# Another order for the lead-in of a gated cross-attention kernel: queries ahead of most keys, masks and two stacks issued later

## The edit

In batch 0, x and the weights of Q are loaded beside the first context block, Q is projected between the first and the second key block, and the layernorm's steps move ahead with it. ScalarE issues the four first mask loads behind the first context transposes instead of at the start. GpSimd fills the constant rows of the stacks of groups 2 and 3 after the T step of group 0 instead of at the start. ScalarE, not VectorE, moves the values of batch 0 out of PSUM, and their bias is added by a matmul of one row. SyncE loads the stacks of groups 2 and 3 after the fifth second score of group 0 instead of behind the stores of the upper half's Q.

```diff
     if b == 0:
-        jobs = []
-        for kb in blocks:
-            jobs += [("cT", 0, kb), ("cT", 1, kb), ("k", 0, kb)]
-        jobs += [("xT", 0, 0), ("xT", 1, 0), ("q", 0, 0)] + masks + [("k", 1, kb) for kb in blocks] + [("q", 1, 0)]
+        near = [[("cT", 0, kb), ("cT", 1, kb), ("k", 0, kb)] for kb in blocks]
+        jobs = near[0] + near[1][:2] + [("xT", 0, 0), ("xT", 1, 0), ("q", 0, 0)] + near[1][2:] + near[2] + near[3]
+        jobs += masks + [("k", 1, kb) for kb in blocks] + [("q", 1, 0)]
...
-    after = {("k", 0, 2): [("LN", 0)], ("k", 0, 3): [("XN", 0), ("M", 0, 0), ("M", 0, 1)],
-             ("q", 0, 0): [("F",)] + [("M", 0, n) for n in FIRST_MASKS[2:]]}
+    after = {("cT", 1, 0): [("LN", 0)], ("k", 0, 0): [("XN", 0)], ("k", 0, 2): [("M", 0, 0), ("M", 0, 1)],
+             ("k", 0, 3): [("F",)] + [("M", 0, n) for n in FIRST_MASKS[2:]]}
...
-                        if b == 0 and kind == "q":
-                            load_stack(0, 2)
-                            load_stack(0, 3)
...
-                        if kind == "q":
+                        if j == FIRST[-1]:
                             load_near(FIRST.index(j))
...
+                load_x(0)
                 load_block(0, 0)
                 sp.dma_start(wk_s[:, :, :], wk.rearrange("(c p) d -> p c d", p=P)).then_inc(k_weights_in, 16)
...
+                sp.dma_start(wq_s[:, :, :], wq.rearrange("(c p) d -> p c d", p=P)).then_inc(q_weights_in, 16)
...
                 for kb in (1, 2, 3):
                     load_block(0, kb)
-                load_x(0)
...
+                    elif step == ("S", 0, 1, 0):
+
+                        sp.wait_ge(scored, UNIT[step] + 1)
+                        load_stack(0, 2)
+                        load_stack(0, 3)
...
+                constant_rows(0)
+                ones_beside(0)
+                constant_rows(1)
...
+                    elif step == ("T", 0):
+                        constant_rows(2)
+                        constant_rows(3)
...
+                    elif kind == "v":
+                        act.wait_ge(vals_ready, 2)
+                        for t in range(matmul_pieces(kind, i, kb)):
+                            r = keys_in(i + t)
+                            last = nc.scalar.activation(vals[0:r, 0, i + t, 0:H * VW].rearrange("p (h c) -> p h c", h=H)[:, :, 0:DH],
+                                                        ps[0:r, bank, t * D:(t + 1) * D].rearrange("p (h c) -> p h c", h=H), ACT.Copy)
+                        last.then_inc(job_act, 1)
...
+                        if step[1] == 0:
+                            load_first_masks()
                         act.wait_ge(var_ready, step[1] + 1)
...
-                                                    start=c == 0, stop=c == DC - 1)
+                                                    start=c == 0, stop=c == DC - 1 and b > 0)
+                        if b == 0:
+                            pe.wait_ge(consts_ready, 3)
+                            last = nc.tensor.matmul(ps[0:r, bank, piece * D:(piece + 1) * D], w["bo"][0:1, 0:r], bv_s[0:1, :], start=False, stop=True)
```

More of the change, by code:

```diff
@@ L228 @@
     for _j, (_kind, _i, _kb) in enumerate(JOBS[_b]):
-        by = BY_ACT if _kind in ("cT", "xT", "row", "w") or (_kind in ("k", "q") and (_b, _i) != (0, 0)) else BY_DVE
+        by = BY_ACT if _kind in ("cT", "xT", "row", "w") or (_kind, _b) == ("v", 0) or (_kind in ("k", "q") and (_b, _i) != (0, 0)) else BY_DVE
         by[(_b, _j)] = len(by)
@@ L547, in _ @@
                 sp.dma_start(bk_s[:, :], bk.rearrange("(c p) -> p c", p=P), allow_slow_non_contiguous=True).then_inc(k_weights_in, 16)
+                sp.dma_start(wq_s[:, :, :], wq.rearrange("(c p) d -> p c d", p=P)).then_inc(q_weights_in, 16)
+                sp.dma_start(bq_s[:, :], bq.rearrange("(c p) -> p c", p=P), allow_slow_non_contiguous=True).then_inc(q_weights_in, 16)
                 for kb in (1, 2, 3):
                     load_block(0, kb)
-                load_x(0)
-                sp.dma_start(wq_s[:, :, :], wq.rearrange("(c p) d -> p c d", p=P)).then_inc(q_weights_in, 16)
-                sp.dma_start(bq_s[:, :], bq.rearrange("(c p) -> p c", p=P), allow_slow_non_contiguous=True).then_inc(q_weights_in, 16)
                 sp.dma_start(wv_s[:, :, :], wv.rearrange("(c p) d -> p c d", p=P)).then_inc(v_weights_in, 16)
@@ L609, in _, with constant_rows @@
                 nc.gpsimd.memset(ones128[:, :], 1.0).then_inc(consts_ready, 1)
-                for g in range(NG):
+                nc.gpsimd.memset(w["bo"][0:1, 0:P], 1.0).then_inc(consts_ready, 1)
+                pool.wait_ge(consts_ready, 3)
+                def constant_rows(g):
                     rows = ((kst_rows[g][0:32, :], 0.0), (kst_rows[g][96:P, :], ONES), (qst[g][0:32, :, :], ONES), (qst[g][96:P, :, :], 0.0))
@@ L615, in _ @@
                         pool.wait_ge(stack_ready[g], n + 1)
-                    if g == 0:
-                        ones_beside(0)
+                constant_rows(0)
+                ones_beside(0)
+                constant_rows(1)
                 def split(b, j):
@@ L747, in evacuate, with load_first_masks @@
                                                  bias=bias_s[:, i:i + 1]).then_inc(job_act, 1)
+                def load_first_masks():
+                    for n in (0, 1):
+                        qt, c0k, cn = M_PIECES[n]
+                        act.dma_start(m_s[:, n, 0:cn], mask[0, qt * P:(qt + 1) * P, c0k:c0k + cn]).then_inc(m_in[n], 16)
+                    for n in (0, 1):
+                        act.dma_start(m0[:, n, :], mask[0, (2 + n) * P:(3 + n) * P, :]).then_inc(m_first[n], 16)
                 def copy_maxima(gi, n):
@@ L763, in copy_maxima @@
                                       maskrow_d[0:1, 0:SK].rearrange("a (h c) -> a h c", h=1).to_broadcast([1, HG, SK])).then_inc(stack_in[0], 16)
[L765 to L769, removed]
                 for step in ALL:
@@ L881, in keep_values @@
                     v.wait_ge(job_filled, JOB[(b, j)] + 1)
-                    if b < 2:
-                        v.wait_ge(vals_ready, 2 * b + 2)
+                    if b == 1:
+                        v.wait_ge(vals_ready, 4)
                         v.wait_ge(v_weights_in, 4 * 16)
@@ L958, in take_job @@
                         add_projected(j)
-                    elif kind == "v":
+                    elif kind == "v" and b:
                         keep_values(b, j)
@@ L1090, in do_job @@
                             pe.wait_ge(bias_ready, (b + 1) * len(M_PIECES))
-                            pe.wait_ge(consts_ready, 2)
+                            pe.wait_ge(consts_ready, 3)
                         for kt in range(4 * piece, min(4 * piece + 4, KT)):
@@ L1164, in sum_tile @@
                         if g == 0:
-                            pe.wait_ge(job_dve, max(BY_DVE[(b, j)] for j, x in enumerate(JOBS[b]) if x[0] == "v") + 1)
+                            by, done = (BY_DVE, job_dve) if b else (BY_ACT, job_act)
+                            pe.wait_ge(done, max(by[(b, j)] for j, x in enumerate(JOBS[b]) if x[0] == "v") + 1)
                         pe.wait_ge(out_kept, gi)
```

## The program it belongs to

```python
q, k, v = heads(layernorm(x) @ Wq + bq), heads(ctx @ Wk + bk), heads(ctx @ Wv + bv)
energy = einsum('bhqd,bhkd->bhqk', q, k) / sqrt(16)
attn = softmax(where(mask == 0, -1e9, energy))
x = x + tanh(g_xattn) * (einsum('bhqk,bhkd->bhqd', attn, v) @ Wo + bo)
x = x + tanh(g_ffn) * (gelu(layernorm(x) @ bin(w1).T + b1) @ bin(w2).T + b2)
```

## The kernel as it stood

| | |
|---|---|
| median of 3 runs | 1023.49 us |
| the profiled execution | 1020.54 us, of which 1018.7 us is the span |
| busy, share of the span | TensorE 86%, VectorE 70%, ScalarE 56%, GpSimd 27% |
| first score for a maximum | starts at 59.33 us |
| last of the first 64 scores taken by VectorE | ends at about 102.1 us |
| first second score | starts at 116.19 us |

### One profiled run, no edit

The page is one execution under the profiler, slowest core; times in us unless marked ns, Lnnn a source line. Parts: engine busy times, 40 slices in busy tenths (PEclk is TensorE's granted clock), DMA queues, the critical chain, the costliest instruction groups (busy, mean ns, idle before and its releaser), DMA issues. The chain is left out here.

```text
span 1018.7 us, 16080 instructions
## 1 busy us (share of the span) xinstructions
PE 871.4 (86%) x4883; PEld 363.1 (36%) x4960; DVE 716.6 (70%) x2488; ACT 565.9 (56%) x1044; POOL 275.1 (27%) x342
## 2 busy tenths in 40 slices
PE   4268489999995898999989999999888998868887
PEld 2125244343232343432324433322222333334556
DVE  1559288778884676878857776888688881369774
ACT  2200255666664556667645566766576767747440
POOL 9317134424100444141014343210000142060100
PEclk9569699999997999999989999999799999979999
DMA  7454932123814321238153110570701400020001
GB/s 244 121 145 86 166 112 75 48 63 91 133 25 97 116 81 48 61 75 143 32 114 115 33 41 7 109 138 2 184 5 50 150 15 12 1 75 1 21 22 42
DMA packets 50751, 78.97 MB, mean 78 GB/s; under 512 B 13245, under 2 KB 40001, under 8 KB 49217
## 3 DMA queue, kind: packets, MB, share of 16 engines
q1 hardware_dynamic: 45480, 67.37, 28.1%
q0 software_dynamic: 2528, 7.25, 2.1%
q10 hardware_dynamic: 2648, 3.20, 1.0%
HBM read 58.04 MB, written 19.55 MB: 76 GB/s over the span
## 5 line engine op out<-in xcount | busy, mean ns | idle before, releaser
L820 DVE CUSTOM_DVE_ANT_0 junk<-ps,bias 128x401 bf16<-128x401 f32 (+1 forms) x1024 | 535.0, 573 | 172.5 <-PE ps L1129 168.6
L782 ACT ACTIVATE probs<-ps 128x512 f32<-128x512 f32 (+1 forms) x832 | 446.2, 601 | 276.0 <-PE ps L1152 214.7
L1129 PE MATMUL ps<-kst,qst 112*128 112x401 bf16 (+1 forms) x1024 | 347.4, 345 | 42.6 <-DMA qst<-qparts_d 16.8
L1152 PE MATMUL ps<-qst,kst 128*128 128x512 bf16 (+1 forms) x759 | 289.9, 387 | 36.1 <-issue 13.5
L1169 PE MATMUL ps<-probs,vals 128*32 128x512 f32 (+1 forms) x1664 | 223.7, 610 | 3.0 <-ACT probs L782 3.0
L1129 PEld LDWEIGHTS ps<-kst,qst 112*128 112x128 bf16 x1024 | 100.5, 98 | 316.0 <-DVE cmax L820 231.8
L1152 PEld LDWEIGHTS ps<-qst,kst 128*128 128x128 bf16 (+1 forms) x832 | 83.5, 101 | 137.4 <-ACT probs L782 62.9
L820 DVE DVE_READ_ACCUMULATOR2_ANT cmax<- 128x1 f32 x1024 | 84.3, 82 | 0.0
L632 POOL TENSOR_SCALAR kp<-kf 128x512 bf16<-128x512 f32 (+1 forms) x31 | 41.2, 1328 | 144.6 <-ACT kf L746 123.4
L643 POOL DMA_DIRECT2D heads_d<-outs x16 | 9.9, 621 | 222.4 <-DVE outs L835 222.4
L1169 PEld LDWEIGHTS ps<-probs,vals 128*32 128x32 f32 (+1 forms) x1664 | 32.9, 108 | 63.5 <-issue 39.6
(11 more groups left out here) (148 smaller groups left out, 646.0 us busy)
## 6 DMA issues: line engine op xcount, KB each, us to landing
kst<-kparts_d SPq DMA_DIRECT2D x30, 400.2 KB
kparts_d<-kp SPq DMA_DIRECT2D x108, 64.0 KB
qst<-qparts_d SPq DMA_DIRECT2D x96, 64.0 KB
kst<-kparts_d SPq DMA_DIRECT2D x30, 200.1 KB
c_s<-in_ctx_dram SPq DMA_DIRECT2D x11, 512.0 KB, 4.1
m_s<-in_mask_BxSxS_ik_dram SPq DMA_DIRECT2D x12, 401.0 KB, 4.6
m_s<-in_mask_BxSxS_ik_dram SPq DMA_DIRECT2D x12, 399.5 KB, 4.7
heads_d<-outs POOLq DMA_DIRECT2D x16, 256.0 KB, 2.5
```

Of the source, the lines that this page charges most:

```text
L782: nc.scalar.activation(probs[0:r, tile % PR, h, :], ps[0:r, BANK_S + n % RING_S, :], ACT.Exp, scale=SCALE).then_inc(exps, 1)
L820: nc.vector.tensor_tensor_reduce(junk[:, n % RING_C, 0:cn], ps[:, BANK_C + n % RING_C, 0:cn], bias[:, b % 2, qt, c0:c0 + cn], 1.0, LOWEST, ...
L1129: nc.tensor.matmul(ps[:, BANK_C + n % RING_C, 0:cn], qst[g][0:MAX_ROW, h, qt * P:(qt + 1) * P], kst[g][0:MAX_ROW, h, c0:c0 + cn], start=Tr ...
L1152: last = nc.tensor.matmul(ps[0:r, bank, :], kst[g][:, h, kt * P:kt * P + r], qst[g][:, h, :], start=True, stop=not mixed)
```

## Expected

Until the first score only batch 0's lead-in was taken to set the end, and in the maxima VectorE, by a little, the pace. The terms -11 + 4 - 5.5 + 3 gave about -9.5 us, so 1014 us, from 1004 to 1021.

## Measured

The kernel now needs 1.2% more time.

The changed kernel takes 1034.14 us, the median of 4 runs (1032.87 to 1040.49), against 1024.38 us for the kernel before, also 4 runs; the ratio is 1.0124, with a 95% interval of 1.0087 to 1.0161. It is slower by 9.8 us between these medians, and by 12.4 us between the two profiled spans, where 9.5 us less were forecast. The profiled execution took 1032.87 us, of which 1031.1 us is the span.

The account below looks back on a forecast made before the run.

Parts of the forecast that it names:

- the chain up to the first score: Batch 0's lead-in: with x and Q first, the first score for a maximum comes near 48 us instead of 59, -11 us.
- the maxima with the values: Batch 0's maxima: ScalarE takes value evacuations from VectorE, bias matmuls add TensorE work; charged 4 us net.
- the wait for the maxima's rows: TensorE's 11.3 us wait after the maxima: expected to halve without the stack loads of groups three and four, 5.5 us gained.
- a late mask: Group one: batch 1's third mask stands behind 12 us of stack issue in SyncE's queue, VectorE may stall; charged 3 us.
- The way to the other side: Normalisation waits behind GpSimd's fills, chain gains only 3, masks cost 9, bias matmuls 6 against 5.5: 1030 us; slower given 0.07.

## Review

### Why the prediction was wrong

The prediction added up four terms, -11 us for the chain up to the first score, +4 for the maxima with the values, -5.5 for the wait for the maxima's rows and +3 for a late mask, to 1014 us; the kernel took 1034.14 us. For each group of four heads TensorE first makes scores of which VectorE takes the maxima; ScalarE copies these into rows of the group's stack, and then the second scores follow. In between, VectorE prepares the masks of the next batch.

**The main cause.** The largest loss is a stall, which the prediction had at +3 us and which measured +13.1. The stacks of the third and fourth groups (a stack is the set of 11 loads that brings one group's queries and keys; two are 22 loads and 3.2 MB) were moved out of an idle stretch into group one's second scores. There they hold up the third mask of batch 1: VectorE waits 14.57 us for it, takes no maxima meanwhile, and TensorE stops; the stretch from group one's first second score to group two's maxima rows grows from 54.5 to 67.6 us. With the loads (and the fills they need) put back it took 54.8 us; with one of the two stacks moved on to the end of group one it took 58.1 us, and the runs took as long as before the change (ratio 1.0000, 0.9969 to 1.0030).

The prediction named this stall; its term was mis-sized by 10 us. It counted the issue, that a mask stands behind the loads in SyncE's queue, and left out the transfer. Issued at 132.37 us and landed in the 4.8 us of before, the mask would have held up VectorE, which reached it at 132.90 us, for an estimated 4.3 us, close to the charge; it took 15.1 us. With the masks issued from ScalarE's queue instead, 7.7 us earlier, the mask still took 15.9 us to land, and 6.63 us of the wait stayed.

The place of the loads was wrong, not the move as such. Put back altogether, they lengthen the wait for the maxima's rows again by 6.5 us, and their fills, at the start again, come with a first score 3.6 us later, so that group two's maxima rows came only 1.5 us earlier than in the changed kernel. With one stack moved on they came 8.2 us earlier. By the runs' totals, putting back all the loads and putting back the values each returned about half of the loss (ratios 1.0061 and 1.0059 against 1.0124).

The Trainium skill, in "DMA: Bandwidth & Descriptors", section "Queues, rings and completion order", has SyncE and ScalarE each own one ring on each of the same 16 DMA engines, which take turns between the rings. The traces agree in so far as a queue of its own did not speed the mask up: it landed in 15.9 us with the DMA engines at a busy share of 1.06 from 130 to 140 us, and in 15.1 us behind the stacks at 1.03. The taking of turns itself no run here shows.

**The chain up to the first score: -11 us forecast, -1.6 measured.** The step that failed is the one from "Q's part is computed earlier" to "the first score is earlier". The last part was indeed computed 9.8 us earlier (35.78 against 45.57 us). But Q's store now stood behind two prefetches of 512 KB, so that its rows could be loaded only at 39.77 us, after a wait of 2.8 us for the store to land; with the prefetches moved behind the first stack's loads the first score came at 53.31 instead of 57.71 us. Even then SyncE was issuing the stores and loads of five blocks one after another until 51.75 us, with 1.6 us of waiting among them; the prediction had named this limit and still took off too much. That their issue is what remains is read from the timeline; no run shortened it.

**The maxima with the values: +4 us forecast, +7.8 measured.** The mechanism was right, the size was off. The prediction took 0.2 us for each of two bias records, 5 us, and let VectorE's relief take off 1; measured, a tile of values comes every 1.94 us instead of 1.32, 0.62 us more, or 8 us for 13 tiles. With the values moved by VectorE again, and without the bias matmul, this stretch took 46.35 us against 53.35. The 4.5 us that VectorE was spared bought nothing, since TensorE became the pace.

**The wait for the maxima's rows: -5.5 us forecast, -5.9 measured.** Right: without the stack loads around it the time from the copy of the rows to the first second score fell from 11.3 to 5.4 us; with them back it was 11.9 us.

**The sum.** Measured, -1.6 + 7.8 - 5.9 + 13.1 is 13.4 us at group two, and 12.4 us in the span. The way to the other side that the prediction gave (chain -3, masks +9, matmuls +6, rows -5.5, 1030 us) has nearly the sizes that were measured, apart from a mask term that was larger still, and it was given too small a chance. Its reason for the chain was not the one that counted: the normalisations beside GpSimd's fills took 3.36 us instead of 1.38, but the parts were ready 9.8 us earlier all the same, and what was lost was lost in SyncE's queue.

**What stays open.** With both the stacks and the values put back, only the new lead-in is left, and the kernel takes 0.41% more than before (0.11 to 0.71%), some 4 us. In its trace the first score at 61.13 us and a group one of 56.19 us put group two's maxima rows 4.3 us behind; why that group is 1.7 us longer was not followed up. The trace as a whole is 11.5 us longer than that of before. Part of the rest comes with the granted clock: between the fifth and the sixth copy of maxima rows it was 0.86 on average, and the stretch took 73.6 us, against 0.93 and 69.0 us before. With one stack late the runs are level with the kernel before, while the trace is 5.2 us behind at group two; it is the trace of the slowest of ten runs, and by their interval a loss of up to 3 us is not excluded.

### What to carry to other kernels

A transfer that is moved out of an idle stretch has to be made somewhere else: before moving it, look at what the queue, and the DMA engines as a whole, have to deliver in the stretch where it lands, and which engine takes those bytes in order. When a chain runs through a queue of stores and loads, finishing the computing earlier wins only until the queue is the limit, and prefetches that were harmless ahead of a late store are in the way of an early one. Relieving an engine pays only if the engine that takes the work has time to spare; here TensorE, given a bias of one row to add, had none.

### What the hardware showed that was not expected

- A float32 matmul of one row by 256 columns took 426 ns a record (its end is modelled), and one of 128 rows 378 ns; by the pitch, each tile with two such records took 0.62 us more.
- Four normalisations on VectorE (128x256, float32) took 1.38 us among them with no fill beside them, and 3.36 us and 6.04 us beside GpSimd's fills of other tiles; each that ran beside a fill ended about 0.15 us after a fill did. The Trainium skill, in "SBUF — State Buffer", section "SBUF: two separate sides", says that VectorE's two-port modes and GpSimd share a port pair that one of them holds for a whole instruction; the traces agree with that in these ends (the last normalisation of the 6.04 us took 2.93 us and ended at 21.23 us, the fill beside it at 21.08). Which mode VectorE ran in no run shows.
- A mask of 0.4 MB, which took 4.8 us (median) before, took 15.1 us behind the two stacks, and 15.9 us in a queue of its own beside them. After its stall of 13.67 us TensorE ran at a granted clock of 0.50 in the trace, the level of 1.2 GHz, up to 150 us, at 0.53 from 150 to 155 us, and at 1.00, 2.4 GHz, from 155 to 160 us. So the stall may also have cost some of what followed; how much was not separated.
